# Four graph layers on one core: a full-height second score product, and weight halves and additions moved within the first aggregation

## What was changed

The second product of a score used the 64 rows of a head's low key half with the 64 rows of its high query half. Now the low key half is copied to rows 64 to 127 as well, and the product takes all 128 rows of the stacked query, its high and low halves; the low times low term is thereby added to the sum. A stack is six copies in place of five.

In the first layer the high weight halves are made within blocks 3 and 4 of the aggregation (`k` of 2 and 3), between the widenings of count tiles 8 and 9, not after the blocks; both low halves are made after block 3 has been taken out and split, not in and after block 4. The places of the two weights' halves are swapped. GpSimd's additions to x come one after each widening, not four after each block; ScalarE waits for 5 and for 9 of them before the halves, and for all ten before the first y result.

```diff
-        w_pair = [[region(G + 5000 + 1024 * (2 * i + j), [KD, D], F16) for j in range(2)] for i in range(2)]
+        w_pair = [[region(G + 5000 + 1024 * (2 * (1 - i) + j), [KD, D], F16) for j in range(2)] for i in range(2)]
...
                 for dst, src in ((q_both[b][0:DH, :], q_hi), (q_both[b][DH:128, :], q_lo), (k_both[b][0:DH, :], k_hi),
-                                 (k_both[b][DH:128, :], k_hi), (k_rest[b][0:DH, :], k_lo)):
+                                 (k_both[b][DH:128, :], k_hi), (k_rest[b][0:DH, :], k_lo), (k_rest[b][DH:128, :], k_lo)):
...
+            def x_plus_h(t):
+
+                pool.wait_ge(S["h_made"], t + 1)
+                pool.tensor_tensor(x_nm[0:ROWS, t, :], x_nm[0:ROWS, t, :], h32[0][t][0:ROWS, :], ALU.add).then_inc(S["x_plus_h"], 1)
+
             def widen(l, k):
 
-                for j in BY_POOL:
+                for i, j in enumerate(BY_POOL):
...
                     pool.tensor_copy(cntT_16[l][n % QUAD][0:ROWS, :], cntT[0:ROWS, j, :]).then_inc(S["cP_wide"], 1)
+                    if l == 0 and 1 <= len(BY_POOL) * k + i <= TILES:
+                        x_plus_h(len(BY_POOL) * k + i - 1)
...
             for k in range(KD):
                 widen(0, k)
-                for t in range(4 * k, min(4 * k + 4, TILES)):
-                    pool.wait_ge(S["h_made"], t + 1)
-                    pool.tensor_tensor(x_nm[0:ROWS, t, :], x_nm[0:ROWS, t, :], h32[0][t][0:ROWS, :], ALU.add).then_inc(S["x_plus_h"], 1)
...
                         if l == 0 and k >= 1 and j == BY_ACT[3]:
                             agg_upper(k - 1)
+                        if l == 0 and k >= 2 and j == BY_ACT[5]:
+                            if k == 2:
+                                act.wait_ge(S["fit_set"], 1)
+                            act.wait_ge(S["x_plus_h"], (HEAD_HALF, TILES - 1)[k - 2])
+                            weights_first(3 - k)
...
-                    if l == 0 and k >= 2:
-                        if k == 2:
-                            act.wait_ge(S["fit_set"], 1)
-                            act.wait_ge(S["x_plus_h"], TILES)
-                        weights_first(3 - k)
...
             act.wait_ge(S["vec_in"], 16 * 10)
+            act.wait_ge(S["x_plus_h"], TILES)
...
-                if k == KD - 1:
-                    weights_rest(1)
                 dve.wait_ge(S["agg_hi"], k + 1)
                 tt(agg_pair[1][:, k, :], agg_one, agg_pair[0][:, k, :], ALU.subtract).then_inc(S["agg_read"], 1)
-            weights_rest(0)
+                if k == 2:
+                    weights_rest(1)
+                    weights_rest(0)
...
                     if t == 0:
-                        pe.wait_ge(S[f"stack{h % 2}_set"], 80 * (h // 2 + 1))
+                        pe.wait_ge(S[f"stack{h % 2}_set"], 96 * (h // 2 + 1))
...
                     wide_matmul(pe, psW[0], ROWS, q_both[b][:, own], k_both[b], True, False)
-                    wide_matmul(pe, psW[0], ROWS, q_both[b][0:DH, own], k_rest[b][0:DH, :], False, True).then_inc(S["score3_full"], 1)
+                    wide_matmul(pe, psW[0], ROWS, q_both[b][:, own], k_rest[b], False, True).then_inc(S["score3_full"], 1)
```

## What the kernel has to compute

```python
def layer0(x, W_l, b_l, W_r, gamma, beta):        # x: layernorm + relu of the stream
    agg = segment_sum(x[src], dst)
    h = agg / maximum(cnt, 1) @ W_l.T + b_l + x @ W_r.T
    h = (h - mean(h, 0)) * rsqrt(var(h, 0) + EPS) * gamma + beta
    return relu(h) + x
...
def layer3(x, W):
    q, k, v = split(x @ W)                         # 8 heads of 64, q scaled by 64 ** -0.5
    aw = einsum('ehf,ehf->eh', q[src], k[dst])
    alpha = segment_softmax(aw, src)
    return segment_sum(alpha[:, :, None] * v[dst], src)
```

## Baseline

| what | value |
|---|---|
| median of 3 runs | 1214.66 us (1212.89 to 1216.10) |
| profiled execution: its time, its span | 1215.91 us, 1214.2 us |
| mean granted TensorE clock | 0.967 |
| busy: TensorE, VectorE, ScalarE, GpSimd | 92%, 76%, 60%, 9% of the span |

### Its profile

One profiled execution on the slowest core, in us unless ns is written; L12 is line 12 of the kernel. 1 busy time (PEld: TensorE's weight loads), 2 busy tenths in 40 slices (PEclk: granted clock), 3 DMA queues, 4 the chain that ended last, 5 costly groups with the idle time before them and its releaser, 6 DMA issues. The chain is left out here.

```text
span 1214.2 us, 16570 instructions
## 1 busy us (share of the span) xinstructions
PE 1113.2 (92%) x6102; PEld 701.7 (58%) x6102; DVE 918.3 (76%) x1665; ACT 724.9 (60%) x913; POOL 105.8 (9%) x147
## 2 busy tenths in 40 slices
PE   6999988978989968999999999969999999999996
PEld 4666644547765543444455444446557777777775
DVE  6999946137558696989998997945458888888885
ACT  3324756035547665277888876744157777777774
POOL 3000152000013002800000000000000000000000
PEclk9999998988999988999999999979999999999999
DMA  4000000030030001103111100000011101111002
GB/s 159 6 1 1 0 2 1 1 130 10 1 85 12 1 0 39 52 24 127 45 46 46 46 24 4 1 0 1 19 35 28 27 1 27 28 27 27 1 1 85
DMA packets 24628, 35.56 MB, mean 29 GB/s; under 512 B 11858, under 2 KB 13188, under 8 KB 24550
## 3 DMA queue, kind: packets, MB, share of 16 engines
q1 hardware_dynamic: 24550, 34.50, 9.5%
HBM read 25.39 MB, written 2.70 MB: 23 GB/s over the span
## 5 line engine op out<-in xcount | busy, mean ns | idle before, releaser
L63 PE MATMUL wide<-arena 128*128 128x512 f16 (+10 forms) x2172 | 445.7, 355 | 21.5 <-DVE arena L1018 6.0
L63 PEld LDWEIGHTS wide<-arena 128*128 128x128 f16 (+5 forms) x2172 | 243.5, 121 | 196.5 <-issue 54.1
L1889 PE MATMUL wide<-arena 125*65 125x512 f32 (+1 forms) x480 | 180.9, 513 | 0.0
L1468 PE MATMUL wide<-ident,arena 125*125 125x125 f32 (+3 forms) x954 | 131.5, 285 | 13.7 <-ACT arena L654 4.7
L804 ACT ACTIVATE arena<-arena,b 125x1250 f32<-125x1250 f32 x80 | 106.6, 1335 | 54.3 <-PE wide L1889 53.6
L1361 DVE TENSOR_TENSOR arena<-wide,arena 125x1250 f32<-125x1250 f32 x80 | 116.7, 1459 | 26.9 <-PE wide L1877 25.9
L1468 PEld LDWEIGHTS wide<-ident,arena 125*125 125x125 f32 (+3 forms) x954 | 115.8, 186 | 23.5 <-issue 9.0
L898 ACT ACTIVATE arena<-wide 125x1000 f16<-125x1000 f32 x80 | 80.8, 1011 | 79.7 <-PE wide L1468 79.7
L1427 DVE SCALAR_TENSOR_TENSOR arena<-wide,arena 125x1000 f16<-125x1000 f32 x80 | 95.9, 1199 | 33.9 <-ACT arena L898 33.9
L1889 PEld LDWEIGHTS wide<-arena 125*65 125x65 f32 x480 | 62.9, 137 | 100.7 <-issue 94.2
L913 ACT ACTIVATE arena<-arena,neg_max,unit 125x1250 f32<-125x1250 f32 x80 | 114.3, 1429 | 5.7 <-DVE neg_max L1454 5.7
(11 more groups left out here) (276 smaller groups left out, 1316.6 us busy)
## 6 DMA issues: line engine op xcount, KB each, us to landing
arena<-rows_kept SPq DMA_DIRECT2D x15, 625.0 KB, 5.4
arena<-arena SPq DMA_DIRECT2D x40, 156.2 KB, 2.9
arena<-in_L_gnn_W SPq DMA_DIRECT2D x3, 1024.0 KB, 9.0
x_nm<-in_x SPq DMA_DIRECT2D x2, 1250.0 KB
out<-x_nm SPq DMA_DIRECT2D x1, 2187.5 KB
arena<-in_L_gnn_W_l SPq DMA_DIRECT2D x1, 1024.0 KB, 5.7
arena<-in_L_gnn_W_r SPq DMA_DIRECT2D x1, 1024.0 KB, 8.2
arena<-in_L_gnn_Wk SPq DMA_DIRECT2D x1, 1024.0 KB, 5.2
```

What stands on the lines that cost most here:

```text
L63: mm = pe.matmul(ps[0:rows, lo:hi], lhsT, rhs[:, lo:hi], start=start, stop=stop, skip_group_check=True)
L1468: return pe.transpose(dst, src, ident[0:k, 0:k])
L1889: m = pe.matmul(psW[1][0:VA, lo:hi], v_gat[0:ROWS, t, h, :], row_of(n)[:, lo:hi], start=(t == 0), stop=(t == TILES - 1))
```

## A guess before measuring

TensorE was taken to set the last layer's pace until VectorE has no slack. From 1214.7 us, 16 for the scores and 4 for the first aggregation were subtracted, giving 1194.7; predicted 1195 us, range 1185 to 1211.

## Timing with the edit

Change in run time: -1.0%.

The kernel after the change took 1202.33 us (median, 1200.75 to 1203.36), beside 1214.22 us before: 11.9 us less, a ratio of 0.990 with an interval of 0.9882 to 0.9918. The profiled execution took 1200.75 us, with a span of 1199.0 us and a mean granted clock of 0.969 (0.967 before).

The account below looks back on a forecast made before the run.

Parts of the forecast that it names:

- two changes of row count cost 0.24 us a score: Last layer: going from 128 to 64 rows and back costs TensorE 0.24 us a score; filling to 128 saves 19 us.
- 16 of the 19 us that 80 scores save TensorE would reach the end: Last layer: VectorE's 32.7 us slack exceeds the 19 us saved; some is lost where steps couple, so 16 us counted.
- the first aggregation gives 4 of 8.2 us: First layer: of TensorE's waits, 3.9 us for the weight rest and 4.3 us for GpSimd's counts, 4 us go.
- ScalarE's weight half would hold back the last count tile: First aggregation: ScalarE makes a weight half ahead of the last count tile, which TensorE may then wait for.
- spread additions cut part of the 4.3 us of waiting for GpSimd: First aggregation: spreading GpSimd's additions should cut part of TensorE's 4.3 us wait for widened counts.
- The way to no gain: 0.24 us comes from operand changes that stay, and weight halves delay count tiles by 3.9 us; ends near 1218 us.

## Afterwards

### Why the forecast was right in direction, and too high in the scores

The forecast was 1195 us, in a range of 1185 to 1211; the kernel took 1202.3. The gain of 11.9 us has two sources, and the larger is the first layer, not the last. With the weight halves alone moved the kernel took 1208.7 us beside 1215.5; with the scores alone changed 1209.9; with GpSimd's additions alone spread 1212.5. The main cause of the gain is that TensorE no longer waits 3.9 us ahead of the y product (the products with both weights), and so no longer runs at half clock for 5.7 us behind that wait: 6.7 us together. The scores bring 5.3 us and not more, because VectorE has no idle time in every fourth step. The forecast counted 16 us for the scores and 4 for the first layer; the traces show 5.3 and 8.8. That the time still lay in the range owes something to luck: one term was 10.7 us too high, the other 4.8 too low.

**That two changes of row count cost 0.24 us a score: right.** With both products on 128 rows the time from the first product to the next weighing matmul fell from 1.30 to 1.06 us, and the idle 0.27 us before the weight loads on either side of the 64-row product went. The Trainium skill, TensorEngine Tiling (Array Packing), section Key Properties, says that changing the tiling mode drains TensorE. The trace fits that, with 0.24 us for the way to 64 rows and back, but it shows the late weight loads and not the drain itself.

**That 16 of the 19 us that 80 scores save TensorE would reach the end: this step failed.** It rested on the sentence that VectorE's slack is more than 19 us: VectorE idles 32.7 us over 300 ahead of its copy-out of a turned tile. Only 5.3 us arrived: the stage of 80 score steps went from 301.3 to 296.0 us, and to the same 296.0 with the scores alone changed. The slack was a sum over steps, and not where it was needed. A step lasts from one turn (TensorE transposing a tile into `psW[1]`) to the next, and four steps make a round. In two of them TensorE also folds finished tiles (four small products); they took 3.91 and 3.94 us, bound by TensorE, and now take 3.69 and 3.70. One has neither fold nor addition and went from 3.54 to 3.51 us: its turn waits until the tile before has left `psW[1]`, which takes turn, ScalarE's copy and VectorE's copy one after the other. The fourth has VectorE's scaling and adding to x, and it became longer, from 3.90 to 4.14 us. The turns about such a step and its maximum (VectorE's line) in the kernel before:

```profile
997.41 1.29 PE L1468 MATMUL wide<-ident,arena 125*125 125x125 f32 x10
...
1001.01 1.45 DVE L1451 CUSTOM_DVE_ANT_0 arena<-wide,arena 125x1250 f32<-125x1250 f32 x1
...
1001.32 1.31 PE L1468 MATMUL wide<-ident,arena 125*125 125x125 f32 x10
...
1005.21 1.32 PE L1468 MATMUL wide<-ident,arena 125*125 125x125 f32 x10 [0.20 <-ACT arena L913]
```

VectorE's own run in the fourth step, from its maximum to the next turn, is 4.20 us in both kernels (1001.01 to 1005.21 us before, 1004.09 to 1008.29 after), and TensorE, whose part of the step is now shorter, only waits for it (before, ScalarE's exponential ended about as late as VectorE's copy-out). With the step ahead of it, which has a fold, it takes 7.80 us before (997.41 to 1005.21) and 7.83 after (1000.46 to 1008.29): what TensorE gained there went whole. The sum over four steps is 15.29 us before and 15.04 after, 0.25 x 20 = 5 us.

Two kernels settled it. With the second product left out altogether TensorE had an estimated 42 us less to do, and the stage fell by 1.4 us. With VectorE's additions to x left out the stage fell by 11.3 us, to 284.7. So of the 0.24 us a step that TensorE saved, some 0.07 arrive on the mean, and then VectorE and the handover of `psW[1]` hold the stage; TensorE's idle time between 905 and 1165 us rose from 3.6 to 12.2 us.

**That the first aggregation gives 4 of 8.2 us: right in kind, too small.** The forecast saw TensorE wait 3.9 us for VectorE's low weight halves ahead of the y product and 4.3 us for count tiles that GpSimd widens. From the end of the counting matmuls to the first y result it took 142.07 to 222.96 us before and 141.03 to 213.11 after, 8.8 us less. The wait of 3.9 us ahead of the y product went whole, as the weight halves are made before the last of the four blocks closes. What the forecast did not price is the clock. Behind that wait the granted clock was 0.50 (1.2 GHz) for 5.7 us, so that the first y result took 19.9 us from the closing matmuls of the last block; it takes 13.2 now, 6.7 us less, and the same 13.2 with the weight halves alone moved. The Trainium skill, TensorE: Matmul & The Clock Gate, section What's actually happening, says that the throttled clock is the default, which activity releases; the trace agrees, with 0.50 behind an idle stretch of 3.8 us and 1.00 with no idling.

**That ScalarE's weight half would hold back the last count tile: right, and small.** TensorE waits 0.3 us before it, and the last block is 0.5 us longer.

**That spread additions cut part of the 4.3 us of waiting for GpSimd: right.** The wait of 3.6 us in block 2 went with the half clock behind it, 5.2 us; but with the additions alone spread block 1 became 2.4 us longer. Of this 1.5 us come with a wait for its third widening, now 1.4 us, behind GpSimd's first addition and the 6.7 us that GpSimd idles ahead of it. The other 0.8 us come with a stretch of 3.5 us at a granted clock of 0.54, where it was 1.00 before; why the clock fell there is open.

**The way to no gain** (the 0.24 us not due to the row count, the count tiles held back by 3.9 us) did not come about in either half.

### What to carry to other kernels

An engine's idle time, summed over many steps, is no allowance for the others: look at it step by step, and ask which step has none. Here VectorE idled 32.7 us in all, but every fourth step was already full on VectorE, and it alone took back half of what the others gained (0.24 of 0.49 us in four steps). Where a wait of TensorE is to be removed, look in the trace at the granted clock behind it: here the end of one wait of 3.9 us brought 6.7 us, as 5.7 us at half clock went with it, while behind a wait of 1.7 us the clock stayed at 1.00. And where a product of fewer rows stands between full ones, filling it with rows that add harmless terms can cost TensorE nothing: two full products took 1.06 us here, a full and a half one 1.30.

### What the runs showed of the hardware

The length of the half-clock stretch behind a wait varies between executions of like code: the first y product took 15.8 us from its start in the kernel before and 14.7 with only GpSimd's additions spread, both behind a wait of 3.9 us. So what the removal of one such wait brings is uncertain by about a microsecond in a single trace.

GpSimd idled 6.7 to 7.7 us ahead of its first addition in all seven traced kernels, though the profile shows nothing that it waited for; later additions follow a widening at once. Before the change it lay ahead of block 2's widenings, for which TensorE waited 3.6 us; after it, ahead of block 1's third, for which TensorE waited 1.7.

Some of VectorE's work took longer while GpSimd was at work. A VectorE operation on 128 x 1 elements took 0.15 us in the kernel before and 0.70 us after, where it started at 164.64, during an addition of GpSimd that ran from 164.24 to 165.33; it ended with it. A split of 128 x 1250 by VectorE took 1.45 us alone and 2.28 us beside a widening of GpSimd, in both kernels. Not all of it: the copy-out of a block took 1.46 us alone and 1.46 beside a widening. That GpSimd is the cause was not tried.
